# Expert tiles two at a time with a transposed first product, in a graph network with a mixture of experts

## The chip, the core and the metric

The kernel runs on one core of a Trainium2 chip. The time is the device time of one execution in microseconds (us); several executions are summed up by their median. A core has a matrix engine (TensorE, PE in the rows; PEld is its weight load), a vector engine (VectorE, DVE), an engine for functions of one operand (ScalarE, ACT), a general one that here issues the indirect DMAs (GpSimd, POOL), and one that issues the remaining DMAs (SyncE, SP). They run at their own pace and wait for each other by semaphores.

## The reference

Two graph layers come first, then a mixture of experts. For 6250 nodes with 512 features and 100000 edges:

```python
h = layernorm(x)
for layer in (1, 2):                                   # neighbours' mean by segment sums
    h = relu(h @ W_self + mean_of_neighbours(h) @ W_neigh + b)
x = x + h
xf = layernorm(x)
topv, topi = top_k(xf @ Wg, 2)                         # 8 experts, 2 for each row
gate_w = softmax(topv)
h = relu(xf @ W1[e] + b1[e])                           # for each expert e, 512 x 512
y = h @ W2[e] + b2[e]
y = (y - mean(y)) / sqrt(var(y) + eps) * gamma[e] + beta[e]
out = x + sum over the 2 chosen e of gate_w * y[e]
```

## The kernel before

The change lies in the last stage, the experts. Every expert's rows are listed in tiles of 128; the tiles of all experts stand in one row of lists (`lstq`), and each engine loops over tiles q, two to an iteration of the loop so that buffers alternate. Tile counts are found on the chip: an expert has as many tiles as its rows need, and the total is made even.

A tile passes these steps. GpSimd copies its list of rows (`next_rows`, into `idx_x`) and gathers the normalized rows by it (`gather_x`). TensorE transposes them (`x_t_m`); ScalarE makes the high half in 16 bits (`x_hi`), VectorE the low half (`x_lo`). The first product (`mm1`) takes high x high, low x high and high x low: 12 matmuls with 512 columns of weights streamed past a 128x128 tile of the rows. ScalarE scales the result into SBUF (`h_copy`), TensorE transposes it (`h_t_m`), ScalarE adds the bias and clips (`h_relu`, four instructions of 128x128), and makes the high half (`h_hi`); VectorE makes the low half (`h_lo`). The second product (`mm2`) is again 12 matmuls. VectorE adds the bias (`add_b2`), takes the moments (`m_stats`, `m_moments`), and multiplies gate and validity (`m_gate`); ScalarE takes the root (`m_sqrt`); VectorE makes scale and shift (`m_scales`); ScalarE normalizes (`m_norm`); VectorE multiplies by gamma (`times_gamma`) and adds beta and the gate (`plus_beta`). GpSimd scatters the rows into `out` with an adding DMA (`scatter`). Each scatter waits until the one before has landed, since two may name the same row.

The engines' orders for a step q are written out by hand in `tile_m`:

- TensorE: `h_t_m(q-1)`, `mm1(q)`, `x_t_m(q+1)`, `mm2(q-2)`
- ScalarE: `h_relu(q-1)`, `h_hi(q-1)`, `m_sqrt(q-3)`, `h_copy(q)`, `x_hi(q+1)`, `m_norm(q-3)`
- VectorE: `h_lo(q-1)`, `m_scales(q-3)`, the register read of the tile's expert (`experts_at`), `x_lo(q+1)`, `add_b2`, `m_stats`, `m_gate` and `m_moments` of q-2, `times_gamma` and `plus_beta` of q-3
- GpSimd: `gather_x(q+3)`, `gather_gates(q-1)`, `next_rows(q+4)`, `scatter(q-3)`, `next_gates(q)`, `next_places(q-2)`

SyncE loads the experts' weights into two buffers, in pieces of 512 KB. VectorE makes the lists and tile counts right before the stage (`lists`, and the steps on `ntile` and `tcum` behind it).

Of the kernel before, what the change touches and what calls it, by code (L numbers as in the profile page):

```python
# [98 lines left out]
def build(nc, x, src, dst, w_self1, w_neigh1, b1, w_self2, w_neigh2, b2, Wg, W1, eb1, W2, eb2, gamma, beta, out):  # L99
# [7 lines left out]
    with ExitStack() as ctx:  # L107
# [184 lines left out]
        with ExitStack() as c3:  # L292
            m_x2, m_y2 = store_all[:, 13:15], store_all[:, 15:17]
            m_h, m_yb, m_n, m_ng = (store_all[:, i] for i in range(4))
            m_hr = store_all[:, 6].rearrange("p (k n) -> p k n", k=KC)
            gbb = store_all[:, 7:13].rearrange("p (r i) d -> p r i d", r=2)
            m_xT = sbc(c3, "m_xT", [P, 2, KC, P], F16)
# [17 lines left out]
            t_odd = sbc(c3, "t_odd", [1, 1], I32)  # L315
# [5 lines left out]
            lst_v = sbc(c3, "lst_v", [P, NE, TE])  # L321
            lst = sbc(c3, "lst", [P, NE, TE], I32)
# [17 lines left out]
        mxT_p, mh_p, mhT_p, my_p = (ps[:, i, :] for i in range(4))  # L340
# [54 lines left out]
        M = {n: sem(f"m_{n}") for n in ("xT xHi xLo h hc hT hr hHi hLo y yb rg b norm gam out "  # L395
# [21 lines left out]
        LISTED = 2 * NE + 2  # L417
# [14 lines left out]
        def third_last(eng):  # L432

            return eng.value_load(tab_end[0:1, 2:3], min_val=2 * NT - 3, max_val=YT - 5)

# [41 lines left out]
        def biases(dve):  # L477
# [9 lines left out]
            dve.wait_ge(s_bstep, 4)  # L487

# [241 lines left out]
        def _(pool):  # L730
# [58 lines left out]
            def column(q):  # L789

                return lstq[:, q + AHEAD:q + AHEAD + 1] if isinstance(q, int) else lstq[:, bass.ds(q + AHEAD, 1)]

            def next_rows(q, half, landed):

                if landed is not None:
                    alone(pool, M["x"][half], landed)
                pool.tensor_copy(idx_x[:, half:half + 1], column(q)).then_inc(M["idx"], 1)

            def next_gates(q, half, landed):

                if landed is not None:
                    alone(pool, M["g"][half], landed)
                pool.tensor_copy(idx_g[:, half:half + 1], column(q)).then_inc(M["idxg"], 1)

            def next_places(q, half):

                pool.tensor_copy(idx_s[:, half:half + 1], column(q)).then_inc(M["idxs"], 1)

            def gather_x(q, half):
                if not (isinstance(q, int) and q < 2):  # L810
                    alone(pool, M["xT"], q - 1)
                alone(pool, M["idx"], q + 1)
# [4 lines left out]
            def gather_gates(q, half):  # L817
                if not (isinstance(q, int) and q < 2):
                    alone(pool, M["gs"], q - 1)
                alone(pool, M["idxg"], q + 1)  # L820
# [4 lines left out]
            def scatter(q, half):  # L825
                if not (isinstance(q, int) and q == 0):
                    alone(pool, M["scat"], 16 * q)
                alone(pool, M["idxs"], q + 1)
# [4 lines left out]
            def tile_m(q, half, pair):  # L833
                gather_x(q + 3, 1 - half)
                if not isinstance(q, int) or q >= 1:
                    gather_gates(q - 1, 1 - half)
                next_rows(q + 4, half, pair * 16 + 32)
                if not isinstance(q, int) or q >= 3:
                    scatter(q - 3, 1 - half)
                if not isinstance(q, int) or q >= 1:  # L840
                    next_gates(q, half, None if isinstance(q, int) and q < 2 else pair * 16)
                if not isinstance(q, int) or q >= 2:
                    next_places(q - 2, half)
# [4 lines left out]
            next_rows(0, 0, None)  # L848
            gather_x(0, 0)
            next_rows(1, 1, None)  # L850
            gather_x(1, 1)
# [9 lines left out]
            pool.wait_ge(s_lst, LISTED - 1)  # L861
# [9 lines left out]
            for q in range(4):  # L871
                tile_m(q, q % 2, q // 2)
            with pool.Fori(2, within(qT // 2, YT // 2)) as q2:
                for half in range(2):
                    tile_m(q2 * 2 + half, half, q2)
# [1310 lines left out]
```

## Time and profile before

| | |
|---|---|
| median of 3 runs | 2822.71 us (2822.32 to 2830.07) |
| the profiled execution | 2826.28 us |
| its span, which all rows refer to | 2824.5 us |
| busy share of the span: PE, PEld, DVE, ACT, POOL | 82%, 47%, 58%, 32%, 68% |
| matmuls of the first product (L2107, on m_xT) | 1224, that is 102 tiles of 12 |
| matmuls of the second product (L2107, on m_hT) | 1224 |
| scatters (L830) | 102, 1618 ns each on GpSimd |

The two graph layers take the span up to some 2100 us; the expert stage follows. The shares are averages over all of it, so they don't tell what binds the last stage. In a timeline each row is an instruction or a run of equal ones: its start, its length, engine, line of the kernel, operation, what it writes and reads, how many; in brackets stand the time that the engine stood idle ahead of it and what ended that. An instruction can start before the end that is shown for the one ahead of it on its engine, so the distance from start to start is what a step costs in a row of steps.

### The profile page before, as it was taken

To read this page: it belongs to the slowest core of one execution; us is meant where nothing else is said; L and a number is where in the kernel's file an instruction comes from. 1 tells how busy PE (TensorE), PEld (TensorE's weight loads), DVE (VectorE), ACT (ScalarE), POOL (GpSimd) and SP (SyncE) were. 2 spreads that over 40 slices of the span, in tenths; PEclk is the share of its full clock that TensorE was granted. 3 is DMA by queue.
4 is the path that set the end of the run, shared out by engine and by line. 5 is a ranking of instruction groups with operands and counts; after the bars stand their busy time and mean duration, and the time that the engine had idled before them with its cause. 6 is when DMAs were issued, how large, how long until landed. Compare 5 with 4: busy or idle time off the path is not lost.

```text
span 2824.5 us, 56167 instructions
## 1 busy us (share of the span) xinstructions
PE 2329.2 (82%) x11308; PEld 1314.7 (47%) x11309; DVE 1626.9 (58%) x3849; ACT 899.3 (32%) x1691; POOL 1930.4 (68%) x2240
## 2 busy tenths in 40 slices
PE   1287888888888886888988888888878999999995
PEld 0144444444444443555555555555554444445452
DVE  8755555546556443445445454544456777777775
ACT  6521111123333111111111111111115566666663
POOL 1477777777777775777777777777745666666664
PEclk9999998988999998999999999999989999999998
DMA  7788888889999876888888888888864655555443
GB/s 274 266 251 292 284 294 282 254 282 349 333 339 339 259 235 235 263 256 267 258 265 259 264 258 264 261 262 258 265 187 97 134 106 96 118 121 114 92 85 61
DMA packets 239135, 648.10 MB, mean 229 GB/s; under 512 B 46392, under 2 KB 48114, under 8 KB 235976
## 3 DMA queue, kind: packets, MB, share of 16 engines
q0 software_dynamic: 151472, 464.79, 57.2%
q10 hardware_dynamic: 66804, 129.34, 12.9%
q1 hardware_dynamic: 20772, 53.11, 5.5%
q14 instruction: 69, 0.57, 0.1%
q8 instruction: 18, 0.29, 0.0%
HBM read 552.17 MB, written 94.92 MB: 229 GB/s over the span
## 4 chain that ended last, share of the span: by engine, by line
POOL 43%; DMA 26%; issue 19%; DVE 4%; PE 4%; ACT 1%; SPq 1%; POOLq 1%; ACTq 0%; DVEq 0%
POOL store_all L784 42%; DMA out<-store_all,idx_s 13%; DMA store_all<-h_scratch,srcT 5%; DMA store_all<-xn_scratch,srcT 5%; DVE store_all L1835 2%; DMA m_g<-gate_scratch,idx_g 2%; PE ps L1930 1%; PE ps L2107 1%; SPq L422 1%; PE ps L1960 1%; PE ps L1961 1%; DMA ed_i<-in_dst 1%; ACT store_all L918 1%; ACT ln_out L918 0%; DMA xn_scratch<-store_all 0%
## 5 line engine op out<-in xcount | busy, mean ns | idle before, releaser
L784 POOL DMA_INDIRECT store_all<-xn_scratch,srcT x782 | 740.6, 947 | 260.0 <-issue 224.0
L784 POOL DMA_INDIRECT store_all<-h_scratch,srcT x782 | 742.4, 949 | 256.5 <-issue 224.9
L1960 PE MATMUL ps<-store_all,sel 128*128 x1680 | 677.1, 403 | 283.2 <-SPq L673 272.8
L1961 PE MATMUL ps<-store_all,sel 128*128 x1680 | 666.3, 397 | 0.0
L1960 PEld LDWEIGHTS ps<-store_all,sel 128*128 128x128 f16 x1680 | 171.7, 102 | 646.0 <-issue 587.3
L1930 PE MATMUL ps<-wts,sT 128*128 128x512 f32 x1176 | 430.4, 477 | 9.1 <-DVE sT L1475 9.1
L1930 PE MATMUL ps<-wts,aT 128*128 128x512 f32 x1176 | 409.3, 458 | 0.8 <-DVE aT L1481 0.8
L1433 DVE TENSOR_TENSOR sel<-ps,dstT 128x384 f16<-128x384 f32 (+2 forms) x602 | 303.3, 524 | 30.8 <-issue 23.3
L2107 PE MATMUL ps<-wts,m_xT 128*128 (+1 forms) x1224 | 287.2, 385 | 31.9 <-DVE m_xT L1734 31.7
L830 POOL DMA_INDIRECT out<-store_all,idx_s x102 | 165.0, 1618 | 201.6 <-DVE store_all L1835 178.3
L2107 PE MATMUL ps<-wts,m_hT 128*128 x1224 | 282.4, 381 | 5.9 <-DVE store_all L1798 5.9
L1930 PEld LDWEIGHTS ps<-wts,sT 128*128 128x128 f32 x1176 | 230.6, 203 | 96.9 <-issue 31.2
L1029 ACT ACTIVATE sT<-ps 128x512 fp32r<-128x512 f32 x98 | 58.5, 597 | 618.1 <-PE ps L1982 566.1
L1930 PEld LDWEIGHTS ps<-wts,aT 128*128 128x128 f32 x1176 | 220.8, 195 | 55.1 <-issue 1.7
L1961 PEld LDWEIGHTS ps<-store_all,sel 128*128 128x128 f16 x1680 | 170.6, 102 | 75.7 <-issue 14.5
L2107 PEld LDWEIGHTS ps<-wts,m_xT 128*128 128x128 f16 x1224 | 113.0, 99 | 175.1 <-issue 52.7
L1461 DVE TENSOR_REDUCE sel_n<-sel 128x128 f16<-128x2176 f16 x49 | 191.0, 3899 | 0.0
L1558 DVE COPY lg<-ps 128x8 f32<-128x8 f32 x49 | 8.2, 167 | 304.1 <-PE ps L2030 304.1
L1475 DVE TENSOR_TENSOR sT<-ps,sT 128x512 fp32r<-128x512 f32 x98 | 67.8, 692 | 199.7 <-ACT sT L1029 199.3
L2107 PEld LDWEIGHTS ps<-wts,m_hT 128*128 128x128 f16 x1224 | 119.9, 98 | 129.6 <-issue 9.0
L1022 ACT ACTIVATE of_experts<-ps,rdeg 128x512 f32<-128x512 f32 x98 | 67.4, 687 | 275.0 <-PE ps L1973 124.9
L1481 DVE TENSOR_TENSOR aT<-ps,aT 128x512 fp32r<-128x512 f32 x98 | 67.8, 692 | 150.1 <-ACT aT L1034 150.0
(320 smaller groups left out, 3219.3 us busy)
## 6 DMA issues: line engine op xcount, KB each, us to landing
of_experts<-in_L_ffn_W ACTq DMA_DIRECT2D x66, 512.0 KB, 6.6
expert_weights_scratch<-store_all ACTq DMA_DIRECT2D x32, 512.0 KB
wts<-expert_weights_scratch SPq DMA_DIRECT2D x32, 512.0 KB, 5.7
of_experts<-xn_scratch ACTq DMA_DIRECT2D x49, 256.0 KB, 4.2
of_experts<-h_scratch ACTq DMA_DIRECT2D x49, 256.0 KB
store_all<-in_x ACTq DMA_DIRECT2D x49, 256.0 KB, 5.6
store_all<-xn_scratch,srcT POOLq DMA_INDIRECT x782, 4.4
store_all<-h_scratch,srcT POOLq DMA_INDIRECT x782, 4.1
```

Of the source, the lines that this page charges most:

```text
L784: pool.indirect_dma_start(rows[:, t % SLOTS, :], None, rows_d, bass.IndirectOffsetOnAxis(ap=srcT[:, t:t + 1], axis=0)).then_inc(s_rows[t % ...
L830: pool.indirect_dma_start(out, bass.IndirectOffsetOnAxis(ap=idx_s[:, half:half + 1], axis=0), m_y2[:, half], None, compute_op=ALU.add).the ...
L1022: act.activation(agg_s[:], agg_p[p], ACT.Identity, scale=by[:, g:g + 1] if isinstance(g, int) else by[:, bass.ds(g, 1)]).then_inc(S["evac" ...
L1029: act.activation(sT[:, 0].rearrange("p k n -> p (k n)"), sT_p, ACT.Copy).then_inc(S["selfHi"], 1)
L1433: dve.tensor_tensor(sel[:, s:s + w, :], nodes_p[l][:, p, :].unsqueeze(1).to_broadcast([P, w, P]), dstT[:, bass.ds(t, w)].unsqueeze(2).to_b ...
L1461: dve.tensor_reduce(out=sel_n[:, p, :], in_=sel[:, p * ST:(p + 1) * ST, :].rearrange("p k n -> p n k"), axis=AX.X, op=ALU.add).then_inc(S[ ...
L1475: dve.tensor_tensor(sT[:, 1].rearrange("p k n -> p (k n)"), sT_p, sT[:, 0].rearrange("p k n -> p (k n)").bitcast(F32), ALU.subtract).then_ ...
L1481: dve.tensor_tensor(aT[:, 1].rearrange("p k n -> p (k n)"), aT_p, aT[:, 0].rearrange("p k n -> p (k n)").bitcast(F32), ALU.subtract).then_ ...
L1930: i = pe.matmul(out_ap, lhs[:, a, k, :], w[:, b, k, :], start=start and k == chunks[0] and (a, b) == (0, 0), stop=stop and k == chunks[-1] ...
L1960: pe.matmul(agg_p[p], sel[:, s, :], row[:, 0:D], start=k == 0, stop=False)
L1961: pe.matmul(agg_p[p], sel[:, s, :], row[:, D:2 * D], start=False, stop=False) \
L2107: i = pe.matmul(out_ap, lhs[:, a, k, :], w(b, k), start=k == 0 and (a, b) == (0, 0), stop=k == KC - 1 and (a, b) == (0, 1))
```

## The change

Tiles now go two at a time on all engines, in `pair_m` in place of `tile_m`. The first product gives its result transposed: the weights are the stationary operand, 128x128 a piece, and the 256 rows of two tiles of one expert stream past them, in 48 matmuls a pair. `h_copy` and `h_t_m` are gone; `h_relu` reads the product from PSUM and takes the scale along, four instructions of 128x256 a pair. For this both tiles of a pair must be of one expert, so every expert's tile count is rounded up to an even one, and `lists` runs its steps a second time so that the added tile has a list. ScalarE makes the copies of the index lists, two tiles at once, in place of GpSimd. VectorE has a new order, with one register read for a pair, and products with gamma go to two buffers in turn. The steps around the loops (first pairs, last pair) follow the same order.

```diff
-            m_h, m_yb, m_n, m_ng = (store_all[:, i] for i in range(4))
+            m_yb2, m_n, m_ng = store_all[:, 4:6], store_all[:, 2], (store_all[:, 3], store_all[:, 1])
...
             def lists(es, out):
...
+                before, own = lall, lall[:, es, 1:TE + 1]
+                for last in (False, True):
+                    pstep(dve.tensor_tensor(lst_d[:, es], own, before[:, es, 0:TE], ALU.subtract))
+                    pstep(dve.tensor_tensor(lst_v[:, es], lst_d[:, es], valid[:, es], ALU.mult))
+                    if not last:
+                        dve.tensor_copy(lst_a[:, es, 0:1], lall[:, es, 0:1])
+                        pstep(dve.tensor_tensor(lst_a[:, es, 1:TE + 1], lst_v[:, es], lall[:, es, 0:TE], ALU.add))
+                        before = lst_a
...
+            cstep(dve.tensor_copy(t_odd[:], ntile[:]))
+            cstep(dve.tensor_scalar(t_odd[:], t_odd[:], 1, None, ALU.bitwise_and))
+            cstep(dve.tensor_tensor(ntile[:], t_odd[:], ntile[:], ALU.add))
...
+            def pair_m(q, n):
+
+                fixed = isinstance(q, int)
+                if not fixed or n >= 1:
+                    for half in range(2):
+                        gather_gates(q - 2 + half, half, n)
+                if not fixed or n >= 2:
+                    scatter(q - 4, 0, n - 1)
+                for half in range(2):
+                    gather_x(q + 4 + half, half, n + 3)
+                if not fixed or n >= 2:
+                    scatter(q - 3, 1, n - 1)
...
+            def rows_of_pair(q, landed):
+
+                for half in range(2):
+                    alone(act, M["x"][half], landed)
+                act.activation(idx_x[:], columns(q), ACT.Copy).then_inc(M["idx"], 1)
...
+            def places_of_pair(q):
+
+                if not (isinstance(q, int) and q == 0):
+                    alone(act, M["scat"], 16 * q)
+                act.activation(idx_s[:], columns(q), ACT.Copy).then_inc(M["idxs"], 1)
...
+            def mm1(n, w):
+
+                pe.wait_ge(M["hr"], n)
+                pe.wait_ge(M["xLo"], n * 2 + 2)
+                for j in range(KC):
+                    for k in range(KC):
+                        for a, b in ((0, 0), (1, 0), (0, 1)):
+                            i = pe.matmul(mh_p[:, j, :], w(b, k, j), m_xT[:, a, k, :], start=k == 0 and (a, b) == (0, 0),
+                                          stop=k == KC - 1 and (a, b) == (0, 1))
+                i.then_inc(M["h"], 1)
...
+            def pair_m(q, n):
+                fixed = isinstance(q, int)
+                e, e_before = (0, None) if fixed and n == 0 else experts_of(q)
                 pe.wait_ge(s_wset, e + 3)
-                mm1(q, weights_of(e))
-                x_t_m(q + 1, 1 - half, pair * 16 + (16 + half * 16))
-                if not isinstance(q, int) or q >= 2:
-                    mm2(q - 2, weights_of(experts_of(q - 1)[1]), half)
...
+                mm1(n, first_weights(e))
+                for half in range(2):
+                    x_t_m(q + 2 + half, half, n * 16 + 32)
+                if not fixed or n >= 1:
+                    for half in range(2):
+                        mm2(q - 2 + half, second_weights(e_before), half)
```

GpSimd's loop before, the second of its two tiles: the scatter (L830) stands ahead of the copies of the gates' and the places' lists (L803, L807).

```order
L813 DMA store_all<-xn_scratch,idx_x 128x512 [waits m_idx]
L496 REGISTER_ALU [waits m_gs]
L821 DMA m_g<-gate_scratch,idx_g 128x8 [waits m_idxg]
L797 ISA [waits m_x1]
L797 COPY idx_x<-lstq 128x1
L496 REGISTER_ALU
L830 DMA out<-store_all,idx_s 6250x512 [waits m_scat,m_idxs,m_out]
L803 ISA [waits m_g1]
L803 COPY idx_g<-lstq 128x1
L496 ISA
```

GpSimd's loop now, the whole pair: the two scatters are those of L824, with `m_idxs` raised by ScalarE's copy of the places.

```order
L815 DMA m_g<-gate_scratch,idx_g 128x8 [waits m_gs,m_idxg]
L824 DMA out<-store_all,idx_s 6250x512 [waits m_idxs,m_out]
L510 REGISTER_ALU [waits m_xT]
L807 DMA store_all<-xn_scratch,idx_x 128x512 [waits m_idx]
L807 DMA store_all<-xn_scratch,idx_x 128x512 [waits m_xT,m_idx]
L510 REGISTER_ALU [waits m_scat,m_idxs]
L824 DMA out<-store_all,idx_s 6250x512 [waits m_out]
```

The copies are gone from GpSimd, both row gathers stand between the two scatters, and the first scatter of a pair no longer waits for the one before itself, but for the list of its places.

ScalarE's loop before, one of its two tiles: `h_hi` (L1135), `m_sqrt` (L1140), `h_copy` (L1119), `x_hi` (L1114), `m_norm` (L1146).

```order
L1135 ACTIVATE m_hT<-store_all 128x512 [waits m_y,m_hr]
L1139 REGISTER_ALU
L1140 ACTIVATE m_std<-m_mv,eps_col 128x1 [waits s2_mv]
L1117 REGISTER_ALU
L1119 ACTIVATE store_all<-ps,h_sc 128x512 [waits m_hT,m_h]
L1112 REGISTER_ALU
L1114 ACTIVATE m_xT<-ps 128x512 [waits m_h,m_xT]
L1144 REGISTER_ALU
L1145 REGISTER_ALU [waits m_b]
L1146 ACTIVATE store_all<-store_all,m_b,m_rg 128x512 [waits m_gam]
```

ScalarE's loop now, from the second `m_norm` of a pair (L1135) to the copy of the next rows' list (L1147).

```order
L1135 ACTIVATE store_all<-store_all,m_b,m_rg 128x512 [waits m_gam,m_b]
L510 REGISTER_ALU
L1160 ISA [waits m_scat]
L1160 ACTIVATE idx_s<-lstq 128x2
L1106 REGISTER_ALU
L1107 REGISTER_ALU [waits m_xT]
L1108 ACTIVATE m_xT<-ps 128x4x128 [waits m_h]
L1106 REGISTER_ALU
L1108 ACTIVATE m_xT<-ps 128x4x128 [waits m_h,m_xT]
L510 ISA
L1147 ISA [waits m_x0,m_x1]
L1147 ACTIVATE idx_x<-lstq 128x2
```

The copy of the places (L1160) waits for the scatters that have been issued, and the two high halves (L1108) have moved behind it.

VectorE's loop now, its second half: `h_lo` (L1824), gamma (L1862), `m_scales` (L1852 to L1857), beta (L1868).

```order
L1824 TENSOR_TENSOR m_hT<-store_all,m_hT 128x512 [waits m_hHi]
L1862 ISA [waits m_norm]
L1862 TENSOR_TENSOR store_all<-store_all 128x512
L1852 RECIPROCAL m_r<-m_std 128x1 [waits s2_std]
L1855 TENSOR_TENSOR m_rg<-m_r,m_gs 128x1 [waits m_gs,s2_rstd]
L1857 SCALAR_TENSOR_TENSOR m_b<-m_mv,m_rg 128x1 [waits m_rg]
L1867 REGISTER_ALU [waits m_gam]
L1868 ISA [waits m_scat]
L1868 SCALAR_TENSOR_TENSOR store_all<-store_all,m_gs 128x512
L1862 TENSOR_TENSOR store_all<-store_all 128x512 [waits m_norm]
L1867 REGISTER_ALU [waits m_gam]
L1868 SCALAR_TENSOR_TENSOR store_all<-store_all,m_gs 128x512 [waits m_scat]
```

Before, beta followed gamma of the same tile at once; now the scales of the second tile stand between them for the first one, and for the second they still follow each other.

## Rows read from the trace of the kernel before

**Rows 1.** Timeline of GpSimd at scatters; columns as told under the profile.

```profile
2155.80 1.62 POOL L830 DMA_INDIRECT out<-store_all,idx_s  x1 [4.14 <-DVE store_all L1835]
...
2655.67 1.01 POOL L813 DMA_INDIRECT store_all<-xn_scratch,idx_x  x1 [0.15 <-issue]
...
2659.90 1.61 POOL L830 DMA_INDIRECT out<-store_all,idx_s  x1 [1.75 <-DVE store_all L1835]
...
2812.64 1.57 POOL L830 DMA_INDIRECT out<-store_all,idx_s  x1 [3.33 <-DMA out<-store_all,idx_s]
```

**Rows 2.** Busy us by stretch: PE, PEld, DVE, ACT, POOL; granted clock; DMA share; GB/s.

```profile
2600.00:2700.00 100.00, 96.12 (x498) 50.23 (x497) 75.29 (x172) 61.37 (x139) 64.84 (x94) 1.00 0.52 100
...
2126.80:2131.60 4.80, 4.74 (x12) 1.75 (x13) 2.37 (x4) 0.00 (x0) 3.15 (x11) 0.52 0.60 43
```

**Rows 3.** Timeline of VectorE, at the stage's start and over one tile.

```profile
2120.96 0.52 DVE L1753 TENSOR_TENSOR lst_v<-lst_d,valid 128x350 f32<-128x350 f32 x1
...
2126.02 0.69 DVE L1734 SCALAR_TENSOR_TENSOR m_xT<-ps,m_xT 128x512 f16<-128x512 f32 x1
...
2652.66 0.69 DVE L1792 TENSOR_TENSOR m_hT<-store_all,m_hT 128x512 f16<-128x512 f32 x1
2653.26 0.16 DVE L1819 RECIPROCAL m_r<-m_std 128x1 f32<-128x1 f32 x1
...
2653.80 0.16 DVE L1824 SCALAR_TENSOR_TENSOR m_b<-m_mv,m_rg 128x1 f32<-128x1 f32 x1
2654.63 0.69 DVE L1734 SCALAR_TENSOR_TENSOR m_xT<-ps,m_xT 128x512 f16<-128x512 f32 x1 [0.67 <-issue]
2655.25 0.75 DVE L1798 SCALAR_TENSOR_TENSOR store_all<-ps,y_sc,store_all 128x512 f32<-128x512 f32 x1
...
2657.25 0.69 DVE L1829 TENSOR_TENSOR store_all<-store_all 128x512 f32<-128x512 f32 x1
2658.30 0.75 DVE L1835 SCALAR_TENSOR_TENSOR store_all<-store_all,m_gs 128x512 f32<-128x512 f32 x1 [0.36 <-DMA out<-store_all,idx_s]
2658.97 0.69 DVE L1792 TENSOR_TENSOR m_hT<-store_all,m_hT 128x512 f16<-128x512 f32 x1
```

**Rows 4.** Timeline of TensorE in the expert stage.

```profile
2126.86 4.98 PE L2107 MATMUL ps<-wts,m_xT 128*128 128x512 f16 x12 [3.12 <-DVE m_xT L1734]
...
2142.11 2.75 PE L2107 MATMUL ps<-wts,m_hT 128*128 x12
...
2651.52 0.60 PE L2100 MATMUL ps<-ident,store_all 128*128 128x128 f32 x4
2651.95 2.75 PE L2107 MATMUL ps<-wts,m_hT 128*128 x12
2654.54 0.60 PE L2120 MATMUL ps<-ident,store_all 128*128 128x128 f32 x4
2655.51 2.76 PE L2107 MATMUL ps<-wts,m_xT 128*128 x12 [0.37 <-DVE m_xT L1734]
```

**Rows 5.** Scatters (L830), issue to landing: stretches 2640 to 2680, then 2588 to 2616.

```profile
DMA to landing us min/median/max: 4.7/4.8/4.9
...
DMA to landing us min/median/max: 4.8/5.1/5.8
```

**Rows 6.** Timeline of TensorE in the second graph layer: eight matmuls of 128 columns.

```profile
1506.49 0.61 PE L1982 MATMUL ps<-down,of_experts 128*128 128x128 bf16 x8
1506.91 0.95 PE L1930 MATMUL ps<-wts,aT 128*128 128x512 f32 x3
```

**Rows 7.** Timeline of ScalarE over one tile.

```profile
2654.08 0.81 ACT L1146 ACTIVATE store_all<-store_all,m_b,m_rg 128x512 f32<-128x512 f32 x1 [1.19 <-DVE m_b L1824]
2655.33 1.14 ACT L1128 ACTIVATE store_all<-ps,b1T 128x128 f32<-128x128 f32 x4 [0.44 <-PE ps L2120]
...
2657.21 0.29 ACT L1140 ACTIVATE m_std<-m_mv,eps_col 128x1 f32<-128x1 f32 x1
```

**Rows 8.** The chain of work that ended last: start, us, what.

```profile
2806.97 4.69 DMA out<-store_all,idx_s
```

More of the change, by code:

```diff
@@ L823, in gather_gates, with scatter @@
                     .then_inc(M["g"][half], 16)
-            def scatter(q, half):
-                if not (isinstance(q, int) and q == 0):
+            def scatter(q, half, pairs):
+                if half:
                     alone(pool, M["scat"], 16 * q)
-                alone(pool, M["idxs"], q + 1)
+                alone(pool, M["idxs"], pairs)
                 alone(pool, M["out"], q + 2)
@@ L1172, in _ @@
+            for n in range(2):
+                if n == 1:
                     act.wait_ge(s_cnt, CNT_DONE)
[L1173 removed]
+                pair_m(2 * n, n)
             qT = all_tiles(act)
[L1175 to L1177 removed]
+            with act.Fori(2, within(qT // 2, YT // 2)) as n:
+                pair_m(n * 2, n)
+            qz = two_pairs_back(act)
             qe = last_but_one(act)
[L1179 removed]
@@ L1773, in _ @@
             gates()
-            x_lo(0)
+            for half in range(2):
+                x_lo(half, half)
             cstep(dve.tensor_tensor(t_cmp[:], tq[:].unsqueeze(2).to_broadcast([1, TQ, NE]), over_q(tcum[0:1, :]),
@@ L1865, in _, with moments_of, pair_m @@
-            for q in range(4):
-                tile_m(q, q % 2, q // 2 * 16)
-            with dve.Fori(2, within(qT // 2, YT // 2)) as q2:
-                for half in range(2):
-                    tile_m(q2 * 2 + half, half, q2 * 16)
+            def moments_of(q, e, half, landed, before=None):
+                add_b2(q, e, half, before)
+                m_stats(q, half)
+                m_gate(q, e, half, landed)
+                m_moments(q)
+            def pair_m(q, n):
+                fixed = isinstance(q, int)
+                x_lo(q + 2, 0)
+                e = None if fixed and n == 0 else experts_at(q - 2)[0]
+                x_lo(q + 3, 1)
+                if e is None:
+                    h_lo(q, 0)
+                    h_lo(q + 1, 1)
+                    return
+                moments_of(q - 2, e, 0, n * 16)
+                h_lo(q, 0)
+                m_scales(q - 2, 0)
+                moments_of(q - 1, e, 1, n * 16)
+                h_lo(q + 1, 1)
+                times_gamma(q - 2, e, 0)
+                m_scales(q - 1, 1)
+                plus_beta(q - 2, e, 0, None)
+                times_gamma(q - 1, e, 1)
+                plus_beta(q - 1, e, 1, None)
@@ L1870, in _ @@
+            for n in range(3):
+                pair_m(2 * n, n)
+            with dve.Fori(3, within(qT // 2, YT // 2)) as n:
+                pair_m(n * 2, n)
             qe = last_but_one(dve)
+            e = experts_at(qe)[0]
             third = third_last(dve)
-            sent = dve.value_load(tab_end[0:1, 3:4], min_val=2 * NT - 4, max_val=YT - 6)
             landed = qe // 2 * 16 + 16
-            h_lo(qe + 1, 1)
-            m_scales(third, 1)
-            e, e_before = experts_at(qe)
@@ L2105, in product_m, with mm2 @@
+            def mm2(q, w, half, before=None):
+                if not (isinstance(q, int) and q < 2):
+                    pe.wait_ge(M["yb"], q - 1 if before is None else before)
+                pe.wait_ge(M["hLo"], q + 1)
                 for k in range(KC):
                     for a, b in ((0, 0), (1, 0), (0, 1)):
-                        i = pe.matmul(out_ap, lhs[:, a, k, :], w(b, k), start=k == 0 and (a, b) == (0, 0),
+                        i = pe.matmul(my_p[half], m_hT[:, half, a, k, :], w(b, k), start=k == 0 and (a, b) == (0, 0),
```

323 lines of the change are left out of this document (136 added, 187 removed).

## The prediction

> **What bounds the kernel now.** I looked first at where the edited code runs. The share table and the stretches of 100 us place it at the end of the span: the first scatter of an expert tile starts at 2155.80, the last one of 102 at 2812.64 [rows 1], and the span ends at 2824.5. Nothing before about 2117 us is touched. In that stage TensorE is busy for 96% of a stretch and VectorE for 75% [rows 2], so TensorE looks like the bound. The timeline of one tile says otherwise. VectorE's tile runs from the subtraction at 2652.66 to the same one at 2658.97, 6.31 us, and each of its instructions follows the one before with nothing but its own latencies between: 0.67 us in which it reads the expert's number into a register, 0.36 us in which it waits for its own product with gamma [rows 3]. TensorE needs 2.59 us for a product of 12 matmuls, 0.43 us for four transposes, so about 6.1 us for a tile, and shows a wait of 0.37 us for VectorE ahead of one [rows 4]. The scatter starts 0.85 us after VectorE's last step of the tile (2658.30 + 0.75 to 2659.90) [rows 1, 3]; it waits for VectorE, not for the scatter before it. That one has landed by then: a scatter in a quiet stretch lands 4.7 to 4.9 us after its start [rows 5]. So there are three chains of nearly equal length: VectorE 6.31, TensorE 6.1, scatters 4.85 + 1.0. A change that shortens the first two meets the third.
>
> **What the change takes away, adds and moves, for a pair of tiles.**
>
> *TensorE.* The eight transposes of the hidden rows go (two times 0.43 to 0.5 us). The first product of a pair becomes 48 matmuls of 256 columns in place of 24 of 512: as many columns, twice as many weight loads. No row shows 256 columns in 16 bits, so I bound it. At 0.216 us for 512 columns (2.59 / 12) [rows 4], half is 0.108 us and the 48 cost 5.18 us, as now. The nearest row from the other side has 128 columns behind a 128x128 weight load each: eight of them pass from 1506.49 to 1506.91, 0.053 us each [rows 6]. So a load hides even behind half as much streaming, and I take 5.2 us. A pair is then 5.2 + 2 x 2.59 + 2 x 0.43 = 11.2 us; the register read ahead of it may add up to 0.6.
>
> The Trainium skill (TensorE: Matmul & The Clock Gate, Part 3: Packing small matmuls, under "What overlaps and what doesn't") says that a weight load overlaps with matmuls in flight only when it goes to another group of rows. All loads here go to all 128 rows, so by it each load of the pair would lie in the open, which is rival 4. By that rule, [rows 6] do not bear it out: there eight loads of all 128 rows and their matmuls pass in 0.42 us.
>
> *VectorE.* The same instructions, in a new order. From [rows 3] the steps of a tile, start to start, are 0.60 (low half of h), 0.70 (three scales), 0.62 (low half of x), 2.00 (bias, moments, gate), 0.69 (gamma) and 0.67 to 0.69 (beta): 5.28 us. Twice that is 10.56. Of the two waits of 0.36 us for gamma one is now covered by the scales of the other tile (this is what the second gamma buffer is for); one stays. The register read is done once, behind a low half of 0.69 us. ScalarE's own read of that register shows that such a read runs at least partly under an instruction of that length: its ReLU starts 0.44 us after the end of an instruction of 0.81 us [rows 7], where VectorE needed 0.67 behind one of 0.16. So it costs between 0 and 0.67. New is a wait for the second normalization: from the scales' end (2653.80 + 0.16) to ScalarE's start (2654.08) it is 0.12 us, and its instruction takes 0.81 [rows 3, 7]; VectorE has 0.69 us of work for the meantime: 0.2 us. Together 10.56 + 0.36 + 0.2 = 11.1, with the read 11.1 to 11.8.
>
> *GpSimd and ScalarE.* Three index copies for each tile leave GpSimd; ScalarE makes them for two tiles at once, in instructions of 128x2. Its nearest row is the square root of 128x1, 0.29 us [rows 7]. ScalarE's pair has some 7.6 us of work, so the time itself is free. What is not free is a new wait: ScalarE overwrites the list of places only when all scatters so far have landed, and behind that wait stand, in its queue, the high halves of the next two tiles, on which VectorE and then TensorE wait. And the even scatter can only start after that copy.
>
> *The scatter chain* is therefore longer by a hop for every second scatter. Even scatter to landing 4.85 [rows 5]; landing to the start of the odd one 0.98 (2806.97 + 4.69 to 2812.64, where nothing but the landing was missing) [rows 1, 8]; landing again 4.85; landing to ScalarE 0.12, as from VectorE's scales to ScalarE; copy 0.29; copy to GpSimd's start 0.85 as from VectorE. Sum 11.94. The hop goes through two waits with bookkeeping on each engine, as the 0.98 does, which is 0.13 over the 0.85; I add 0.11 for it: 12.05 us a pair. With the smallest landing, 4.7 twice, and no addition it is 11.64; with 4.9 and a hop that is 0.3 slower 12.4. In the meantime GpSimd issues two row gathers of 1.01 us [rows 1] between the scatters, which fits into the 4.85.
>
> So the chain of scatters is the bound, at 12.05 us, in place of VectorE at two times 6.31 and a little; the others have 0.3 to 0.9 us of room.
>
> *More tiles.* The tile count of every expert is now rounded up to an even one. The reference's routing of its own inputs gives the experts 346, 1099, 1430, 1755, 1924, 1595, 2624 and 1727 rows, that is 3, 9, 12, 14, 16, 13, 21 and 14 tiles: 102, as the scatters show. Four are odd, so there are 106 tiles, 53 pairs. Two more pairs cost 24 us.
>
> *The beginning.* Three more VectorE steps for the other experts' lists (0.52 us each), three for the first expert's on a seventh as many columns, which I put at half of that, and the rounding delay the first low half from 2126.02 by about 2.6 us [rows 3]. The first product then waits for two tiles: it starts at 2130.0. In the kernel before, the first product took 4.98 us for 12 matmuls [rows 4], against 2.75 later, after a wait of 3.12 us; TensorE's granted clock was 0.52 there [rows 2], the lower of its two levels, 1.2 GHz of 2.4; so I give the pair's first product 4.8 us at that level (half of its columns) and 2.7 at the higher one: end 2137.5. High halves, ReLU, and the second first product follow until 2147.6, transposes and the first second product until 2151.2. Before, that second product ended at 2144.9 [rows 4] and the first scatter followed 10.9 us later; with the same 10.6 to 10.9 the first scatter starts at 2161.9, 6 us late.
>
> *The loads of weights.* In them a scatter lands at 5.1 in the median and 5.8 at most, against 4.8 [rows 5]: about 2 us for each of six loads, 12 us, now all on the chain. The kernel before loses about as much there by other waits; I count it whole because I build the new time from its start.
>
> **Sum**, on the profiled execution (2826.28 us, span 2824.5): first even scatter 2161.9; 52 pairs later, 52 x 12.05 = 626.6, the last one at 2788.5; loads 12: 2800.5; odd scatter 5.8 later: 2806.3; from there to the end as before, 2824.5 - 2812.64 = 11.9: 2818.2. That is 6.3 us less. The median of the runs shown is 3.6 us under the profiled execution, so I put the median after at 2822.7 - 6.3 = 2816.4.
>
> **Rivals.** (1) *The hand-overs are quicker*: landings of 4.7 and a hop without the addition give 11.65 us; 52 x 0.4 = 21 us less, a median of 2795. For it: VectorE at 11.1 and TensorE at 11.2 would allow it. Against it: the median landing is 4.8 to 4.9. (2) *The even scatter shares the DMA engines with two gathers*. Before, one gather of rows follows each scatter while it is on its way; now two do, behind the even one. If that holds the even landing up by 0.45 us, the pair takes 12.5, 23 us more than forecast: 2840, slower than before. It decides from 12.17 us a pair (no gain) and is slower beyond 0.3% from 12.34. Against it: lone scatters at the end of the span land in 4.69 [rows 8], hardly sooner than those with a gather behind them. (3) *VectorE stays the bound*: register read in the open, 11.8, and small waits for ScalarE, which now does the ReLU ahead of the high half, add 0.5: 12.3 us, 13 us over the forecast, 2829. (4) *Weight loads are not hidden*: 24 more loads of about 0.1 us make TensorE's pair 13.6 us; 52 x 1.55 = 81 us over, 2897. [rows 6] speak against it.
>
> **How the numbers follow.** A difference under 0.3% (8.5 us) can't be told from no change here. Forecast 0.50: its bounds, 11.85 to 12.25 us a pair, reach from 2806 to 2827, so 0.16 of it falls to faster, 0.33 to no difference, 0.01 to slower. Rival 1 has 0.22, all faster. Rival 2 has 0.14, slower but for 0.02. Rival 3 has 0.10, of it 0.07 no difference and 0.03 slower. Rival 4 has 0.04, slower. Faster 0.38, same 0.42, slower 0.20. The range, 2798 to 2834, leaves out part of rival 1 below, rival 4 and the larger part of rival 2 above.
>
> **What would show it.** In the profile after: 106 scatters, and in quiet stretches even scatters 12.0 us apart; odd ones 5.8 us behind the even ones, even ones 6.2 behind the odd; GpSimd's idle time before even scatters ended by ScalarE's copy, and ScalarE's copy itself waiting for the scatter. The first product's 48 matmuls should take 5.2 us, VectorE should show short waits for the high half of x in each pair, and the first scatter should start near 2162. If VectorE shows no such wait, it is the bound (rival 3); if the odd scatter comes 6.3 us or more behind the even one, it is rival 2; if even scatters are 11.7 us apart, rival 1. A pair of 13 us with TensorE busy throughout would be rival 4.

## The result, and the profile after

The changed kernel takes 2836.89 us in the median of six runs (2833.48 to 2839.77), the kernel before 2822.22 beside it (2819.11 to 2830.07): a ratio of 1.0048, with an interval of 1.0037 to 1.0059. It is slower by half a per cent, where no difference, on the fast side, had been forecast, and it lies above the forecast range. The profiled execution took 2833.48 us, with a span of 2831.7; it is the lowest of the six.

The page of the changed kernel answers first with its chain of work that ended last (part 4: shares of the span, by engine), and with two of the groups of part 5 (instructions and how many; busy us, mean ns of one; idle us of the engine ahead of them, and what ended it).

```profile
DMA 19%; issue 4%; PE 1%; POOLq 1%; ACT 0%; ACTq 0%; POOL 0%; DVE 0%
...
L2139 PE MATMUL ps<-m_xT,wts 128*128 128x256 f16 x2544 | 297.5, 279 | 48.9 <-ACT store_all L1118 43.7
...
L824 POOL DMA_INDIRECT out<-store_all,idx_s x106 | 179.4, 1692 | 202.7 <-DVE store_all L1868 112.9
```

There are 106 scatters and 2544 matmuls of the first product, that is 53 pairs of 48. A scatter's mean on GpSimd is 1692 ns where it was 1618; that turns out to matter.

Busy time in the stretch that [rows 2] show of before, in the same columns:

```profile
2600.00:2700.00 100.00, 92.17 (x640) 63.12 (x638) 75.39 (x176) 54.73 (x120) 60.02 (x48) 0.98 0.51 102
```

TensorE is busy for 92% in place of 96%: it has got room and does not use it. The timeline of GpSimd (start, length, engine, line, operation; idle time ahead and what ended it) answers to [rows 1]:

```profile
2641.73 1.62 POOL L824 DMA_INDIRECT out<-store_all,idx_s  x1 [1.89 <-DVE store_all L1868]
2643.65 0.99 POOL L807 DMA_INDIRECT store_all<-xn_scratch,idx_x  x1 [0.30 <-issue]
2644.94 1.33 POOL L807 DMA_INDIRECT store_all<-xn_scratch,idx_x  x1 [0.30 <-issue]
2647.60 1.60 POOL L824 DMA_INDIRECT out<-store_all,idx_s  x1 [1.33 <-issue]
...
2653.68 1.61 POOL L824 DMA_INDIRECT out<-store_all,idx_s  x1 [1.85 <-DVE store_all L1868]
```

An even scatter (the first of a pair), 5.87 us later the odd one, 6.08 us later the next even one: 11.95 us. This stretch is one of the quick ones; the median over all pairs is 12.40. What stands between them is shown by the chain of work in the same stretch (start, length, what):

```profile
2641.73 4.78 DMA out<-store_all,idx_s
...
2647.60 4.75 DMA out<-store_all,idx_s
...
2652.54 0.21 ACT idx_s L1160
...
2653.68 4.84 DMA out<-store_all,idx_s
```

Landing, hop to the odd scatter, landing, ScalarE's copy, hop to the even one (a hop is the time from a landing to the start of the next scatter); in this stretch nothing else is on the path. (The idle time ahead of the even scatter is put down to VectorE, L1868, which had been done some 3 us earlier with the even tile's rows; the chain names the copy.) VectorE and TensorE wait for it:

```profile
2640.43 0.75 DVE L1868 SCALAR_TENSOR_TENSOR store_all<-store_all,m_gs 128x512 f32<-128x512 f32 x1 [0.83 <-DMA out<-store_all,idx_s]
2641.39 0.69 DVE L1758 SCALAR_TENSOR_TENSOR m_xT<-ps,m_xT 128x512 f16<-128x512 f32 x1 [0.21 <-ACT m_xT L1108]
```

These are VectorE's last step of a pair, which waits for the odd scatter's landing, and its first step of the next.

```profile
2633.39 5.40 PE L2139 MATMUL ps<-m_xT,wts 128*128 128x256 f16 x48
2638.63 1.04 PE L2129 MATMUL ps<-ident,store_all 128*128 128x128 f32 x8
2639.50 5.34 PE L2149 MATMUL ps<-wts,m_hT 128*128 x24
2644.68 5.40 PE L2139 MATMUL ps<-m_xT,wts 128*128 128x256 f16 x48
```

TensorE's pair, start to start, is 5.24 + 0.87 + 5.18 = 11.29 us where it does not wait.

Since landings and hops follow each other without a gap, the stage can be added up from them: each scatter's start from the timeline, its landing from the trace, and the hop as what is left to the next start. For the profiled execution, against the terms of the prediction:

| term | predicted, us | measured, us |
|---|---|---|
| first even scatter | 2161.9 | 2158.3, of which -3.7 from the graph layers |
| 104 landings to the last even scatter | 104 x 4.85 + 12 = 516.4 | 526.7 |
| 52 hops from even to odd | 52 x 0.98 = 51.0 | 58.1 |
| 52 hops from odd to even | 52 x 1.37 = 71.2 | 70.3 |
| last odd scatter and the end | 5.8 + 11.9 | 5.7 + 12.6 |
| end of the span | 2818.2 | 2831.7 |

The mean of a pair is 12.60 us, against 12.05 predicted (12.28 with the loads). In the kernel before, two tiles took 13.02 us in the mean. So the pair did get shorter, by 0.4 us; over the 50 pairs between the first and the last scatter before, that is 21 us, and two pairs more cost 25.

### The profile page after: what moved, and what is told of

It reads as the page before. It is cut to its first block and busy times, and to the rows that moved or that the text cites. A ratio compares the mean times of both kernels' runs of the same rounds, so it can differ in the third digit from the quotient of the medians.

```text
span 2831.7 us, 56566 instructions
## 1 busy us (share of the span) xinstructions
PE 2303.1 (81%) x12288; PEld 1400.7 (49%) x12289; DVE 1636.1 (58%) x3902; ACT 855.3 (30%) x1569; POOL 1915.1 (68%) x1944
## 5 line engine op out<-in xcount | busy, mean ns | idle before, releaser
L1958 PE MATMUL ps<-wts,sT 128*128 128x512 f32 x1176 | 424.6, 472 | 14.1 <-DVE sT L1498 14.1
L2139 PE MATMUL ps<-m_xT,wts 128*128 128x256 f16 x2544 | 297.5, 279 | 48.9 <-ACT store_all L1118 43.7
L824 POOL DMA_INDIRECT out<-store_all,idx_s x106 | 179.4, 1692 | 202.7 <-DVE store_all L1868 112.9
L2139 PEld LDWEIGHTS ps<-m_xT,wts 128*128 (+1 forms) x2544 | 249.8, 100 | 105.7 <-issue 69.3
L807 POOL DMA_INDIRECT store_all<-xn_scratch,idx_x x110 | 123.4, 1122 | 44.3 <-issue 32.0
```

The source lines that it names most:

```text
L807: pool.indirect_dma_start(m_x2[:, half], None, xn2_d, bass.IndirectOffsetOnAxis(ap=idx_x[:, half:half + 1], axis=0)) \
L824: pool.indirect_dma_start(out, bass.IndirectOffsetOnAxis(ap=idx_s[:, half:half + 1], axis=0), m_y2[:, half], None, compute_op=ALU.add).the ...
L1958: i = pe.matmul(out_ap, lhs[:, a, k, :], w[:, b, k, :], start=start and k == chunks[0] and (a, b) == (0, 0), stop=stop and k == chunks[-1] ...
L2139: i = pe.matmul(mh_p[:, j, :], w(b, k, j), m_xT[:, a, k, :], start=k == 0 and (a, b) == (0, 0), stop=k == KC - 1 and (a, b) == (0, 1))
```

## The experiments

Two theories were set against each other first. **A**: the chain of scatters sets each pair, and every us in a landing or a hop counts. **B**: VectorE's new order sets it (the register read, its waits for ScalarE and for its own results).

**The wait taken away, in the changed kernel.** Odd scatters go to a second tensor, with a semaphore of their own.

```diff
-                if half:
-                    alone(pool, M["scat"], 16 * q)
...
-                pool.indirect_dma_start(out, bass.IndirectOffsetOnAxis(ap=idx_s[:, half:half + 1], axis=0), m_y2[:, half], None,
-                                        compute_op=ALU.add).then_inc(M["scat"], 16)
+                pool.indirect_dma_start((out, odd_d)[half], bass.IndirectOffsetOnAxis(ap=idx_s[:, half:half + 1], axis=0), m_y2[:, half], None,
+                                        compute_op=ALU.add).then_inc(M["scat"][half], 16)
```

> The changed kernel, with the odd scatter of each pair sent to a second tensor, so that it no longer waits for the even one to land (the rows of every second tile are missing from the output). Theory A, the chain of scatters sets the pair: the pair falls from 12.6 us to what TensorE needs, 11.3 to 11.7, over 52 pairs 47 to 68 us, so about 2780 against 2836.9 of the changed kernel. Theory B, VectorE's new order (register read, waits for ScalarE) sets the pair: no change beyond 5 us, about 2834.

Measured: 2774.93 us, 0.982 of the kernel before (0.9805 to 0.9835), 64 us or more below the changed kernel (1.0048 of the kernel before). Its timeline of TensorE in a quiet stretch:

```profile
2609.36 5.40 PE L2141 MATMUL ps<-m_xT,wts 128*128 128x256 f16 x48
2614.60 1.04 PE L2131 MATMUL ps<-ident,store_all 128*128 128x128 f32 x8
2615.48 5.34 PE L2151 MATMUL ps<-wts,m_hT 128*128 x24
2620.66 5.40 PE L2141 MATMUL ps<-m_xT,wts 128*128 128x256 f16 x48
```

TensorE now runs without a wait here, 11.30 us a pair; the median distance between even scatters is 11.24. Theory B falls: with the order of VectorE's steps untouched, that median fell by more than 1 us, from 12.40.

**The same wait taken away in the kernel before**, by the same edit.

> The kernel before, with the same wait taken away in the same way: odd scatters go to a second tensor and do not wait for the even ones (every second tile's rows are missing from the output). Theory A: VectorE sets its tiles at 6.3 to 6.4 us, so only the slow scatters beside weight loads are saved, 0 to 15 us of 2822, about 2814. If the kernel before were also bound by its scatters, it would fall by as much as the changed one, 40 us or more.

Measured: 2821.73 us, 0.999 (0.998 to 1.0). The same edit is worth 64 us in one kernel and 3 in the other: the chain of scatters became the bound with the change. (It does not tell which of VectorE and TensorE bound the kernel before; that was read from rows alone.)

**Copies of the places tile by tile.** ScalarE copies each tile's list as soon as the scatter before the last has landed; GpSimd waits for the landing itself.

```diff
-                if half:
+                if not (isinstance(q, int) and q == 0):
                     alone(pool, M["scat"], 16 * q)
-                alone(pool, M["idxs"], pairs)
+                alone(pool, M["idxs"], q + 1)
...
-                    places_of_pair(q - 4)
+                    places_of_tile(q - 4, 0, None if fixed and q == 4 else q * 16 - 80)
...
+                    places_of_tile(q - 3, 1, None if fixed and q == 4 else q * 16 - 64)
```

> The changed kernel, with the list of places copied for each tile on its own, each as soon as the scatter before the last has landed, so that an even scatter waits for the landing itself and not for ScalarE's copy behind it; the high halves then stand behind the even landing, 6 us earlier. Theory A: the step from an odd landing to the even scatter falls from the 1.34 us read in the profile to the 1.10 of the other step, 52 x 0.24 = 12 us: about 2825. Theory C, that the high halves held up behind the copy set the pair: VectorE starts each pair several us earlier, and the time falls by 40 us or more, to 2795 or below. Theory B: no change, 2837.

Measured: 2832.51 us, 1.0028 (1.0017 to 1.0038): 0.2% below the changed kernel's ratio on record, half of the 12 us that A had. The hop from odd to even fell from 1.35 to 1.05 us in the mean, a little more than A had it; but the two landings, 10.33 us for a pair, were longer than the 10.10 of the changed kernel's trace. A theory C, that the held-up high halves set the pair, falls: they stood 6 us earlier, and no 40 us came of it.

**One gamma buffer.**

```diff
-            m_yb2, m_n, m_ng = store_all[:, 4:6], store_all[:, 2], (store_all[:, 3], store_all[:, 1])
+            m_yb2, m_n, m_ng = store_all[:, 4:6], store_all[:, 2], (store_all[:, 3], store_all[:, 3])
...
             def times_gamma(q, e, half):
+                alone(dve, M["out"], q + 1)
```

> The changed kernel, with one gamma buffer in place of two; each product with gamma then waits for VectorE's own last step on that buffer. Theory A: VectorE has room, so 0 to 2 us slower: 2837 to 2839. Theory B: the second product with gamma stands behind its own wait of some 0.2 to 0.4 us in each pair, 52 x 0.3 = 10 to 20 us slower: 2847 to 2857.

Measured: 2847.12 us, 1.008 (1.0067 to 1.0094). By the time alone this looked like B. But the hops are the changed kernel's (1.12 and 1.36 us), and what is longer is the sum of the landings: 548.9 us for 106 of them against 536.1 in the changed kernel's trace. VectorE's second step with beta still waits for a landing, 0.74 us here:

```profile
2650.30 0.69 DVE L1863 TENSOR_TENSOR store_all<-store_all 128x512 f32<-128x512 f32 x1
2651.74 0.75 DVE L1869 SCALAR_TENSOR_TENSOR store_all<-store_all,m_gs 128x512 f32<-128x512 f32 x1 [0.74 <-DMA out<-store_all,idx_s]
```

So the question became why landings differ.

**The changed kernel once more**, unaltered, beside the next three.

> The changed kernel once more, unaltered, as the partner on this chip for the three runs beside it: 1.0048 times the kernel before, as on record, 2835 to 2840.

Measured: 2844.68 us, 1.0078 (1.0065 to 1.009), more than on record and than was expected. Its 106 landings add up to 546.2 us, 10.1 more than in the first trace; the hops are the same (1.12 and 1.35 us), and the first scatter starts 1.2 us later. Together that is its span, 2843.1, which is 11.4 longer. Landings go into the changed kernel's time one for one, and they are not the same from one set of runs to the next. The runs with split copies and with one gamma buffer were made in an earlier set, on another chip, so ratios this close can't rank them: against the one reading of the changed kernel one gamma buffer is 0.3% slower, against the other no slower. What speaks against an effect of the buffer is its trace: the same hops, and landings as long as the unaltered kernel shows here.

**The landing waited for last.** GpSimd passes its waits one by one; now what has long come stands first.

```diff
+                alone(pool, M["out"], q + 2)
+                alone(pool, M["idxs"], pairs)
                 if half:
                     alone(pool, M["scat"], 16 * q)
-                alone(pool, M["idxs"], pairs)
-                alone(pool, M["out"], q + 2)
```

> The changed kernel, with GpSimd's waits ahead of a scatter in another order: what has long come (VectorE's rows, the list of places for an odd one) first, the landing or the copy that is really waited for last. Theory A: each wait that is still to be passed after the landing costs 0.1 us, two ahead of an odd scatter, one ahead of an even one: the hops fall from 1.13 and 1.35 us to 0.93 and 1.25, 52 x 0.3 = 16 us, if the landings stay as they are: about 2821. A theory in which the scatters don't set the pair expects no change.

Measured: 2817.85 us, 0.9985 (0.9977 to 0.9994); 27 us less than its partner. The hops fell to 0.86 and 1.25 us, from 1.12 and 1.35: 52 x 0.36 = 19 us. The landings fell by 12 us as well, which was not expected. Half of that lies in the few landings over 5.8 us (6 of them in place of 8), the other half in the rest; the section on the hardware comes back to it.

**Both hops shortened**: split copies, and the landing waited for last.

> The changed kernel with a list of places copied for each tile on its own (as in the run that did that alone) and the landing waited for last on GpSimd. Theory A: both hops fall to 0.85 to 0.95 us from 1.13 and 1.35, 52 x 0.65 = 34 us: about 2803. If landings grow when scatters follow each other faster, as the run with the split copies showed (10.33 us for two in place of 10.10), 12 us of it are given back: 2815.

Measured: 2799.0 us, 0.9917 (0.9904 to 0.993): faster than the kernel before by 23 us and than its partner by 46. Both hops are 0.86 us. In the source view of its scatters, and in its busy time by stretch, it reads:

```profile
L824 POOL DMA_INDIRECT out<-store_all,idx_s x106: 1559/1613/2105, 2158.1 to 2784.1; - x106
its engine sat idle before it (us, times) until:
  DMA out<-store_all,idx_s: 160.7, 100
...
DMA to landing us min/median/max: 4.6/4.9/7.3
```

```profile
2600.00:2700.00 100.00, 99.94 (x705) 69.52 (x703) 80.47 (x191) 59.01 (x140) 66.66 (x53) 1.00 0.51 88
```

By this view 100 of the 106 scatters now wait for the landing last, and TensorE is busy for all of a quiet stretch: scatters and TensorE are about level there.

**The rows of an expert loaded one after the other.** The longest landings stand beside the three loads that SyncE issues at once for bias, gamma and beta (start, length of the issue):

```profile
2608.71 0.33 SPq L682 DMA_DIRECT2D store_all<-in_L_ffn_b  x1
2609.14 0.43 SPq L682 DMA_DIRECT2D store_all<-in_L_ffn_gamma  x1
2609.66 0.38 SPq L682 DMA_DIRECT2D store_all<-in_L_ffn_beta  x1
```

The scatter that started at 2608.34 took 8.4 us to land.

```diff
                     sp.dma_start(gbb[:, par, i], at(d).to_broadcast([P, D])).then_inc(s_expert[par], 16)
+                    if landed is not None and i < 2:
+                        alone(sp, s_expert[par], landed + 16 * (5 + i))
```

> The changed kernel, with the three loads of an expert's rows (bias, gamma, beta, each spread over 128 partitions) one after the other on SyncE, each waiting for the one before, in place of all three at once. Theory A, with the landings of 6.0 to 8.4 us put down to these loads: the six long landings lose 1 to 2.5 us each, 6 to 14 us: 2823 to 2831. If the 512 KB pieces of weights are what delays the scatters, no change: 2837.

Measured: 2840.49 us, 1.0065 (1.0051 to 1.0079), 4 us less than its partner, with overlapping intervals. The longest landings shrank from 8.3 us to 6.8, but there are more of them; landings over 5.8 us exceed 4.9 by 12.4 us together, against 18.6. That the loads' bunching costs time is likely, but these runs can't tell it from no change. Together with both shorter hops it comes to the same:

> Both shorter hops of the run with split copies and the landing waited for last, with the three loads of rows one after the other as well. Theory A: the hops are worth what they were (0.9917 of the kernel before), the rows' loads 0 to 6 us: 2793 to 2799.

Measured: 2801.53 us, 0.9908 (0.9892 to 0.9923).

**Tile counts rounded down.**

```diff
-            own = pool.value_load(tab_end[0:1, 1:2], min_val=2 * NT, max_val=YT - 3)
...
-            cstep(dve.tensor_tensor(ntile[:], t_odd[:], ntile[:], ALU.add))
+            cstep(dve.tensor_tensor(ntile[:], ntile[:], t_odd[:], ALU.subtract))
```

> The changed kernel, with odd tile counts rounded down to even ones in place of up: 49 pairs in place of 53 (the last tile of four experts is missing from the output). Theory A: four pairs less at 12.0 to 12.7 us each, 48 to 51 us: about 2788 to 2792 where the changed kernel takes 2837 to 2845; half of it, 25 us, is what the rounding up from 102 tiles to 53 pairs costs. If the added tiles ran for nothing beside other work, less than 30 us.

Measured: 2794.73 us, 0.9893 (0.9878 to 0.9909), against 1.0048 and 1.0078 of the changed kernel: 44 to 52 us for four pairs, 11 to 13 each. Rounding up adds two pairs to the 51 of the kernel before, so half of it, 22 to 26 us, is its price.

**No loads of later experts**, in the changed kernel and in the one before; each load of weights and rows moves one partition only.

```diff
-                                     wsplit_d[bass.ds(e * 2 + c, 1), :, h].rearrange("a p m n -> (a p) m n")) \
+                                     wsplit_d[bass.ds(e * 2 + c, 1), 0:1, h].rearrange("a p m n -> (a p) m n")) \
```

> The changed kernel, with the loads of the later experts' weights and rows cut to one partition (later experts then use the wrong weights). Theory A: the long landings go, 13.7 to 18.7 us over 4.9 us in the profiles, and some tenths on those at the edge of the loads: 17 to 25 us less, about 2815 to 2822. If the landings are long for another reason, less than 5 us.

> The kernel before with the same loads cut in the same way. Its pairs of tiles took 13.02 us in the mean and 12.73 in the median, so 50 x 0.3 = 15 us less, about 2807, whatever the wait is that the loads cause there. Were its slack of 0.5 us for each scatter enough to cover the loads, no change.

Measured: 2828.53 us, 1.0007 (0.9998 to 1.0016), for the changed kernel, 12 to 20 us less by its two ratios, where 17 to 25 had been expected; and 2811.72 us, 0.9948 (0.9935 to 0.9962), for the one before, 14.5 us less. No landing is over 5.5 us then. The source views of the scatters, first of the changed kernel, then of the one before:

```profile
L826 POOL DMA_INDIRECT out<-store_all,idx_s x106: 1560/1616/2127, 2163.9 to 2816.0; - x106
...
DMA to landing us min/median/max: 4.6/4.9/5.5
```

```profile
L832 POOL DMA_INDIRECT out<-store_all,idx_s x102: 1569/1621/1641, 2157.2 to 2799.3; - x102
...
DMA to landing us min/median/max: 4.6/4.9/5.0
```

The loads cost both kernels about the same. And without them the changed kernel's pair still takes 12.43 us in the mean, not 12.05. Its landings have a mean of 4.98 us there, those of the kernel before 4.86: a part of its long landings has nothing to do with loads.

## Why the prediction was wrong

**The bound after was right**: the chain of scatters. The runs with the wait taken away show that it binds the changed kernel and not the one before. That VectorE at 6.31 us a tile bound that one, and not TensorE at 6.1, no run separates.

**The costs on TensorE were right, VectorE's was put a little too high.** The first product of a pair takes 5.24 us (5.2 predicted), TensorE's pair 11.29 (11.2). VectorE's pair has 10.6 to 10.9 us of work (11.1 to 11.8 predicted) and 0.8 to 1.4 us of waiting for landings in a quiet stretch. The rule of the Trainium skill on weight loads (TensorE: Matmul & The Clock Gate, Part 3: Packing small matmuls, under "What overlaps and what doesn't") says that a load overlaps with matmuls in flight only when it goes to another group of rows. It does not hold for these 48 loads of all 128 rows: they pass under 48 matmuls of 256 columns in 5.24 us, as [rows 6] had it.

**The beginning came out right, in part by luck.** VectorE's rows in the changed kernel:

```profile
2111.22 0.58 DVE L1766 TENSOR_TENSOR valid<-rank,nrow 128x400 f32<-128x400 f32 x1
...
2124.88 1.29 DVE L1758 SCALAR_TENSOR_TENSOR m_xT<-ps,m_xT 128x512 f16<-128x512 f32 x2
```

The kernel before has the first of these steps, L1743, at 2114.95, so the graph layers, which the change does not touch, ended 3.7 us earlier in this execution. From that step to the first low half it takes 13.66 us, where it took 11.07 [rows 3]: 2.6 more, as predicted. The first scatter at 2158.3 is the forecast 2161.9 less those 3.7, to 0.1 us. But two misses cancel on the way, as TensorE's rows show:

```profile
2139.17 6.88 PE L2139 MATMUL ps<-m_xT,wts 128*128 128x256 f16 x48 [2.80 <-ACT store_all L1118]
...
2146.75 5.34 PE L2149 MATMUL ps<-wts,m_hT 128*128 x24
```

The first product of the second pair starts after TensorE has waited 2.80 us for the ReLU and takes 6.88 us, where later ones take 5.40; the granted clock from 2138 to 2144 was 0.72 in the mean, so part of it ran at the lower of the two levels, 1.2 GHz of 2.4. The first tile's second product ends at 2149.3 (2.59 us after 2146.75), 1.8 us later than forecast; the scatter follows 9.0 us behind it, where 10.6 to 10.9 had been put.

**The step that failed is the price of a scatter in the chain, and with it the sum.** The mechanism stood; two of its terms were too small, and the range had no room for them.

- *The landing.* The forecast had 104 x 4.85 + 12 for the loads = 516.4 us; 526.7 were measured. The mean of the trace before, 4.97 us with its loads, would have given 517, so the reading of that trace was fair; what failed is that landings were taken over from it unchanged. In the changed kernel 21 of the 106 scatters, 20 of them odd, were held up on GpSimd by VectorE: 18 of them, which have no landing over 5.8 us, land after 5.26 us in the mean, the 82 others without such a landing after 4.86. For all 21 that makes some 8 us; landings over 5.8 us exceed 4.9 by 13.7 us together, 2 more than the 12. The runs without loads show it by themselves: 24 odd scatters held up land after 5.33 us, the other 29 odd ones after 4.85, and all of the kernel before after 4.86. In the kernel before no scatter is held up, so no row gave a hint of it; their timing is made by the new order.
- *The hop from even to odd*, 0.98 us from the last row of the trace before, is 1.12 in the mean: 7.1 us over 52 pairs. That row lies outside the loop; what makes the 0.14 was not taken apart. The hop from odd to even was sized right (1.35 for 1.37), with parts that were not: ScalarE's copy takes 0.21 us in place of 0.29 and starts 0.18 after the landing in place of 0.12.
- *Room for it in the range*: 12.25 us was taken as the upper end of a pair's bounds without loads. In the run without loads it is 12.43.

Together 16.5 us over 52 pairs (10.3 + 7.1 - 0.9), 0.7 at the end, and 3.7 back from the graph layers: 13.5 us in the span. The other 7 us of the miss in the median (20.5) come from the offset between a profiled execution and the runs: 3.6 us had been taken off for it, and this time the profiled execution lay 3.4 below the median. Without these 7 us, which are chance, the median would have lain just inside the range.

**Rivals.** The second had the sign and nearly the time (2840), by the wrong mechanism: even scatters, with the two gathers behind them, are hardly slower (4.92 us in the mean without the long ones, 4.89 before); the slow ones are the odd ones that VectorE holds up (5.26). The first (quicker hand-overs), the third (VectorE stays the bound) and the fourth (weight loads in the open) did not come about. That the price of two more pairs, 24 us, would eat up the gain was in the sum; the run with counts rounded down gives 22 to 26 us.

## What to carry to other kernels

An order that moves the bound onto a chain of transfers, each waiting for the landing of the last, takes on their spread: what slack on another engine covered before, a landing beside a load or a scatter held up, then counts in full. It is the mean that must be put in, and the mean of the old order need not be that of the new one: look for what the new order puts beside the transfer. In such a chain put the wait that really comes last at the end of the list of waits, and leave no other engine's step between landing and next start: the two edits together were worth 46 us here, against the changed kernel run beside them. And when two kernels differ by half a per cent, add up the chain's parts in both traces before believing in a cause: one of these experiments seemed to show an effect of a buffer, and its longer landings were those that the unaltered kernel shows as well.

## What the runs showed of the hardware that was not expected

**A scatter that starts while VectorE works on two operands from SBUF waits for it.** Two odd scatters of the changed kernel, on GpSimd:

```profile
2745.28 2.10 POOL L824 DMA_INDIRECT out<-store_all,idx_s  x1 [1.46 <-issue]
...
2770.57 1.60 POOL L824 DMA_INDIRECT out<-store_all,idx_s  x1 [1.29 <-issue]
```

and VectorE at the same times:

```profile
2745.21 0.69 DVE L1824 TENSOR_TENSOR m_hT<-store_all,m_hT 128x512 f16<-128x512 f32 x1
...
2770.69 0.69 DVE L1824 TENSOR_TENSOR m_hT<-store_all,m_hT 128x512 f16<-128x512 f32 x1
```

The first scatter starts 0.07 us after VectorE's subtraction and takes 2.10 us; it ends 1.48 us after the subtraction does. The second starts 0.12 us before it and takes 1.60. They landed 5.37 and 4.88 us after their starts. In five traces (the changed kernel twice, split copies, one gamma buffer, rows one after the other) 126 scatters over 1.75 us end 1.47 to 1.50 us after the end of such an instruction: a subtraction (L1824) or a product with gamma (L1862), now and then the step with beta (L1868). What decides is the moment: in these five traces 119 scatters start 0.05 to 0.40 us after the start of such an instruction, and 117 of them take over 1.75 us; 49 start between 0.05 us before it and 0.04 us after it, and none takes over 1.61. The low half of x (L1758), whose other operand lies in PSUM, does a scatter no harm: 50 even scatters of the changed kernel start during it and take 1.61 to 1.63 us. Before, the source view shows 102 scatters of 1567 to 1640 ns. The Trainium skill (SBUF — State Buffer, "Who interferes with whom") says that a VectorE instruction with two inputs in SBUF contends with a GpSimd instruction that reads SBUF, that the shared port is an exclusive lock, and that the order of issue decides who is blocked. The trace agrees, with the scatter as the one that reads (its list of places lies in SBUF): it is held up when VectorE started first, and not when it started first itself.

That is where most of the changed kernel's added landing time went. It is also a part of why the run with the landing waited for last gained 12 us more than its hops: its odd scatters start at another moment of VectorE's pair, and only 2 of the 53 took over 1.8 us, against 20 in the kernel beside it. About 6 of the 12 us are that part; the other 6 lie in landings over 5.8 us, which exceed 4.9 by 12.4 us together in place of 18.6, and which differ from run to run. That the hold-up and the long landing are cause and effect is read from these times; no run moved VectorE's instruction alone.

**Passing a wait costs 0.1 us or more on GpSimd even when it is long fulfilled**: two of them moved ahead of the landing shortened the hop by 0.26 us, one by 0.10.
